# Merging two 128-column projections of an attention layer into one, with SBUF copies behind it, and multiplying Wv by Wo on the chip

**Trace summary.** The page is one execution under the profiler, slowest core; times in us unless marked ns, Lnnn a source line. Parts: engine busy times, 40 slices in busy tenths (PEclk is TensorE's granted clock), DMA queues, the critical chain, the costliest instruction groups (busy, mean ns, idle before and its releaser), DMA issues.

```text
span 1201.5 us, 17631 instructions; the slowest of 8 cores (1188.5 to 1201.5 us)
## 1 busy us (share of the span) xinstructions
PE 985.4 (82%) x5748; PEld 767.6 (64%) x5748; DVE 967.1 (80%) x3650; ACT 688.9 (57%) x1031; POOL 136.7 (11%) x259
## 2 busy tenths in 40 slices
PE   2789999999999989989889998565655438898997
PEld 2588898999889877767667775323434324555554
DVE  1599999889898877898889889869999678877751
ACT  1488888888788877767767774123222022444443
POOL 0000000000000000122213112114334040000000
PEclk9999999999999999989999999677777558788887
DMA  5000000000000000000000000100000000000000
GB/s 120 18 1 1 1 2 1 1 1 1 1 1 1 1 1 1 1 1 1 2 1 1 1 1 1 18 10 1 1 1 1 0 1 1 1 1 1 1 6 12
DMA packets 21528, 6.53 MB, mean 5 GB/s; under 512 B 16099, under 2 KB 21310, under 8 KB 21438
## 3 DMA queue, kind: packets, MB, share of 16 engines
q1 hardware_dynamic: 20134, 4.31, 1.9%
q10 hardware_dynamic: 1304, 1.11, 0.3%
HBM read 4.89 MB, written 0.52 MB: 5 GB/s over the span
## 4 chain that ended last, share of the span: by engine, by line
PE 44%; DVE 42%; issue 5%; ACT 5%; SPq 2%; POOL 1%; DMA 0%; DVEq 0%; ACTq 0%
PE ps L1411 37%; DVE rings L1052 6%; PE ps L1601 6%; DVE stage L1138 3%; DVE rings L1049 3%; DVE pt_rest L1066 3%; DVE top L1119 3%; DVE sims L1116 2%; DVE stage L1339 2%; DVE best L1136 2%; DVE sims L1095 2%; DVE top L1091 1%; ACT pt_high L670 1%; PE ps L1450 1%; POOL stage L597 1%
## 5 line engine op out<-in xcount | busy, mean ns | idle before, releaser
L1052 DVE CUSTOM_DVE_ANT_0 rings<-rings 114x1025 f32<-114x1025 f32 x144 | 178.5, 1240 | 5.0
L670 ACT ACTIVATE rings<-ps 114x1026 f32<-114x1026 f32 (+1 forms) x146 | 150.0, 1027 | 40.0 <-PE ps L1450 24.1
L761 ACT ACTIVATE rings<-rings,rowmax 114x1025 f32<-114x1025 f32 x144 | 165.5, 1150 | 6.1 <-DVE rowmax L1052 5.9
L1601 PE MATMUL ps<-ident,rings 114*114 114x114 f32 x1296 | 151.2, 262 | 6.2 <-DVE pt_rest L1066 4.0
L1601 PEld LDWEIGHTS ps<-ident,rings 114*114 114x114 f32 x1296 | 135.2, 135 | 29.2 <-issue 19.9
L1411 PE MATMUL ps<-pt_whole,v_whole 114*128 114x342 f32 x432 | 137.1, 453 | 0.0
L858 ACT ACTIVATE big<-ps 114x684 f32<-114x684 f32 (+1 forms) x108 | 75.5, 739 | 102.4 <-PE ps L1411 101.4
L1339 DVE TENSOR_REDUCE stage<-ps 114x1 f32<-114x342 f32 (+1 forms) x216 | 99.2, 508 | 35.6 <-PE ps L1411 35.4
L597 POOL TENSOR_TENSOR stage<-top 114x16 f32<-114x16 f32 (+5 forms) x144 | 41.2, 324 | 671.5 <-DVE top L1099 588.9
L1411 PE MATMUL ps<-k_high,q_parts 128*114 128x342 f32 x432 | 111.0, 366 | 1.6 <-DVE k_rest L1025 1.1
L1066 DVE TENSOR_TENSOR pt_rest<-ps,pt_high 114x1026 fp32r<-114x1026 f32 x72 | 88.2, 1226 | 23.1 <-ACT pt_high L670 22.2
(11 more groups left out here) (259 smaller groups left out, 1856.0 us busy)
## 6 DMA issues: line engine op xcount, KB each, us to landing
base<-in_position_table SPq DMA_DIRECT2D x1, 513.0 KB
w_v<-in_L_attn_Wv ACTq DMA_DIRECT2D x1, 512.0 KB
w_o<-in_L_attn_Wo ACTq DMA_DIRECT2D x1, 512.0 KB
w_q<-in_L_attn_Wq SPq DMA_DIRECT2D x2, 256.0 KB
w_k<-in_L_attn_Wk SPq DMA_DIRECT2D x2, 256.0 KB
routes<-in_L_ffn_W_q SPq DMA_DIRECT2D x2, 256.0 KB
routes<-in_L_ffn_wk SPq DMA_DIRECT2D x24, 8.0 KB, 1.8
routes<-in_L_ffn_wv SPq DMA_DIRECT2D x24, 8.0 KB, 1.8
```

Of the source, the lines that this page charges most:

```text
L670: return nc.scalar.activation(dst, src, ACT.Copy)
L761: nc.scalar.activation(mring[:, u % 3, 0:SEQ], mring[:, u % 3, 0:SEQ], ACT.Exp, bias=rowmax[:, u % UNITS:u % UNITS + 1], scale=-1.0, accum ...
L1052: nc.vector.tensor_tensor_reduce(out=mring[:, s % 3, 0:SEQ], in0=ring[:, s % 3, 0:SEQ], in1=mring[:, s % 3, 0:SEQ], scale=-1.0 / math.sqrt ...
L1601: last = nc.tensor.transpose(ps[0:T, at:at + T], mring[:, u % 3, T * kt:T * (kt + 1)], ident[0:T, 0:T])
```

**Starting point.**

| | before |
|---|---|
| median of 3 runs | 1203.1 us (1202.92 to 1205.15) |
| the profiled execution | 1203.68 us |
| its span on the slowest core | 1201.5 us (8 cores: 1188.5 to 1201.5) |
| TensorE (PE) busy | 985.4 us (82%) |
| TensorE weight loads (PEld) busy | 767.6 us (64%) |
| VectorE (DVE) busy | 967.1 us (80%) |
| ScalarE (ACT) busy | 688.9 us (57%) |
| GpSimd (POOL) busy | 136.7 us (11%) |

**Task.**

```python
def _L0_attn_ref(x, Wq, Wk, Wv, Wo, bo, gamma, beta):
    K, H = (64, 8)                      # D = 128
    q = (x @ Wq).reshape(b, s, H, K)
    k = (x @ Wk).reshape(b, s, H, K)
    v = (x @ Wv).reshape(b, s, H, D)
    scores = jnp.einsum('bqhk,bshk->hbqs', q, k) / np.sqrt(K)
    scores = jnp.where(scores == 0, jnp.float32(-1e9), scores)
    att = jax.nn.softmax(scores, axis=-1)
    o = jnp.einsum('hbqs,bshd->bqhd', att, v).reshape(b, s, H * D)
    o = o @ Wo + bo
    y = o + x
    ...                                 # layer norm of y, gamma, beta
```

**Change tried.** Three things are changed. q and k of a head come from one projection with a 128-column weight (k in rows 0 to 63, q in rows 64 to 127), so a head has three such jobs, in slots 1, 2 and 4 of nine, where it had six; each is split once into a high part and a rest. Six SBUF-to-SBUF DMAs for each head, 64 partitions x 1026 float32 each, then put the parts where the score matmuls want them. In the scores the roles are exchanged (k high and k rest are stacked, and q high and q rest are held twice), and their number and size stay. Last, Wv and Wo are multiplied head by head at the start (eight transposes and eight matmuls, jobs of the kind "m"), so that v is already projected by Wo, and the output projection of a tile becomes a plain transpose.

```diff
-    jobs = [(-1, 0, kind, 0, c) for kind in "qk" for c in range(NC)]
+    jobs = [(-1, 0, "p", 0, c) for c in range(NC)] + [(-1, 0, "m", 0, c) for c in range(4)]
...
-            if r % 3 != 0:
-                n = 2 * (r // 3) + r % 3 - 1
-                jobs.append((s, 0, "qk"[n // 3], head + 1, n % 3))
+            if r in PAIR_SLOTS:                       # (1, 2, 4)
+                jobs.append((s, 0, "p", head + 1, PAIR_SLOTS.index(r)))
...
-            for twice in range(2):
-                for dst, src in ((w_q0, Wq), (w_k0, Wk)):
-                    load(dst[:, :, K0 * twice:K0 * (twice + 1)], src.rearrange("m (h d) -> m h d", h=H0))
+            for n, src in enumerate((Wk, Wq)):
+                load(w_kq0[:, :, K0 * n:K0 * (n + 1)], src.rearrange("m (h d) -> m h d", h=H0))
...
+            def move_parts(head):
+                low, high = slice(0, K0), slice(K0, 2 * K0)
+                sp.wait_ge(rest_done, splits_before(last_job("p", head)) + 1)
+                if head >= 2:
+                    sp.wait_ge(score_ps, NT * (head - 1))
+                for dst, rows, src, from_rows in ((k_both, low, kq_high, low), (k_both, high, kq_rest, low),
+                                                  (q_high, low, kq_high, high), (q_high, high, kq_high, high),
+                                                  (q_rest, low, kq_rest, high), (q_rest, high, kq_rest, high)):
+                    sp.dma_start(dst[rows, head % 2, :].bitcast(FP32),
+                                 src[from_rows, :].bitcast(FP32)).then_inc(moved, 16)
...
                     else:                             # ScalarE: the high part
-                        dst = q_parts if kind == "q" else k_high
-                        copy(dst[:, head % 2, CH * c:CH * (c + 1)], bank[:, 0:CH]).then_inc(high_done, 1)
+                        if c == 0 and head:
+                            act.wait_ge(moved, 16 * MOVES * head)
+                        copy(kq_high[:, CH * c:CH * (c + 1)], bank[:, 0:CH]).then_inc(high_done, 1)
...
                     else:                             # VectorE: the rest
-                        rows = slice(K0, 2 * K0) if kind == "q" else slice(0, 2 * K0)
-                        src = (q_parts if kind == "q" else k_high)[rows, head % 2, part]
-                        dst = (q_parts if kind == "q" else k_rest)[rows, head % 2, part]
-                        whole = bank[rows, 0:CH]
+                        src, dst, whole = kq_high[:, part], kq_rest[:, part], bank[:, 0:CH]
...
+            def fuse_weights(i, c):
+                if c == 2:
+                    pe_.wait_ge(fuse_sb, 2)
+                first = job_bank(i) * BANK
+                for n in range(4):
+                    hh = 4 * (c % 2) + n
+                    dst = ps[:, first + n * D:first + (n + 1) * D]
+                    if c < 2:
+                        last = nc.tensor.transpose(dst, w_vo[:, hh, :], ident[:])
+                    else:
+                        last = mm(dst, w_vT[:, hh, :], w_o0[:, hh, :])
+                last.then_inc(fuse_ps, 1)
...
-                            last = mm(dst, xnT[:, T * t:T * (t + 1)], w_v0[:, D * (head % H0):D * (head % H0 + 1)])
+                            if (head, c, j) == (0, 0, 0):
+                                pe_.wait_ge(fuse_sb, 4)
+                            last = mm(dst, xnT[:, T * t:T * (t + 1)], w_vo[:, head % H0, :])
                         else:
-                            last = mm(dst, oT[:, c % 2, T * j:T * (j + 1)], w_o0[:, head % H0, :])
-                    if kind in "qk":
-                        w = w_q0 if kind == "q" else w_k0
-                        last = mm(bank[:, 0:CH], w[:, head % H0, :], xnT[:, CH * c:CH * (c + 1)])
+                            last = nc.tensor.transpose(dst, oT[:, c % 2, T * j:T * (j + 1)], ident[:])
+                    if kind == "p":
+                        last = mm(bank[:, 0:CH], w_kq0[:, head % H0, :], xnT[:, CH * c:CH * (c + 1)])
...
-                        if t == 0 and head:
-                            pe_.wait_ge(rest_done, splits_through("k", head))
-                        for n, k_part in enumerate((k_high, k_rest)):
+                        if t == 0:
+                            pe_.wait_ge(moved, 16 * MOVES * (head + 1))
+                        for n, q_part in enumerate((q_high, q_rest)):
                             for c in range(NC):
-                                last = mm(ps[0:T, c * BANK:c * BANK + CH], q_parts[:, head % 2, T * t:T * (t + 1)],
-                                          k_part[:, head % 2, CH * c:CH * (c + 1)], start=(n == 0), stop=(n == 1))
+                                last = mm(ps[0:T, c * BANK:c * BANK + CH], q_part[:, head % 2, T * t:T * (t + 1)],
+                                          k_both[:, head % 2, CH * c:CH * (c + 1)], start=(n == 0), stop=(n == 1))
```

More of the change, by code:

```diff
@@ L66 @@
 HIDDEN_STEP = 3
+PAIR_SLOTS = (1, 2, 4)
+MOVES = 6
 WHOLE_HEADS = range(H0, IMAGES * H0)
@@ L127 @@
 JOBS = lookahead_jobs()
+FIRST_JOBS = sum(job[0] < 0 for job in JOBS)
 def ring_items():
@@ L186, in is_split @@
 def is_split(job):
-    return job[2] in "qk" or (job[2] == "v" and job[3] not in WHOLE_HEADS)
+    return job[2] == "p" or (job[2] == "v" and job[3] not in WHOLE_HEADS)
 def projections_before(i):
-    return sum(job[2] in "qkv" for job in JOBS[:i])
+    return sum(job[2] in "pv" for job in JOBS[:i])
 def split_units(n):
@@ L211, in job_bank @@
 def job_bank(i):
-    return i if i < 2 * NC else 7
+    return i if i < FIRST_JOBS else 7
 def vit_kernel(nc, x, cls_tok, W, Wq, Wk, Wv, Wo, bo, gamma, beta, W_q, keys, down, up, qkv,
@@ L244, in vit_kernel @@
         rank = sb("rank", [T, NT])
-        base = sb("base", [T, NT, D])
+        base_ = sb("base", [128, NT, D])
+        base = base_[0:T, :, :]
         w_tok = sb("w_tok", [F, D])
-        w_q0 = sb("w_q0", [D, H0, 2 * K0])
-        w_k0 = sb("w_k0", [D, H0, 2 * K0])
-        w_v0 = sb("w_v0", [D, H0 * D])
+        w_kq0 = sb("w_kq0", [D, H0, 2 * K0])
+        w_vo = sb("w_vo", [D, H0, D])
         w_o0 = sb("w_o0", [D, H0, D])
@@ L304, in vit_kernel @@
         WIDE = 17424
-        arena_words = WIDE + 2 * NT * CH + 4
+        arena_words = WIDE + 2 * NT * CH + 4 + 560
         arena = nc.lookup_mloc(sb("arena", [128, arena_words])).addr
@@ L315, in vit_kernel @@
         big, o = place("big", 0, [128, WIDE])
-        q_parts, o = place("q_parts", 0, [128, 2, SP], FR)
-        k_high, o = place("k_high", o, [128, 2, SP], FR)
-        k_rest, o = place("k_rest", o, [128, 2, SP], FR)
+        q_high, o = place("q_high", 0, [128, 2, SP], FR)
+        q_rest, o = place("q_rest", o, [128, 2, SP], FR)
+        k_both, o = place("k_both", o, [128, 2, SP], FR)
+        kq_rest, o = place("kq_rest", o, [128, SP], FR)
+        kq_high = nc.alloc_sbuf_tensor_at("kq_high", [128, SP], FR, offset=nc.lookup_mloc(base_).addr)
+        w_vT = chosen[:, 0:H0 * D].rearrange("p (h n) -> p h n", h=H0)
         at_v = o
@@ L394, in vit_kernel @@
         rest_done = signal("rest_done")
+        moved = signal("moved")
+        fuse_ps = signal("fuse_ps")
+        fuse_sb = signal("fuse_sb")
         score_ps = signal("score_ps")
@@ L530, in _ @@
             load_late(rb2[:], r_b2.rearrange("(a n) -> a n", a=1))
+            def move_parts(head):
[8 more added lines that the diff above has]
+                                 src[from_rows, :].bitcast(FP32)).then_inc(moved, 16)
+            for head in range(IMAGES * H0):
+                move_parts(head)
             def load_routes():
@@ L721, in high_part @@
                         return
+                    if kind == "m":
+                        act.wait_ge(fuse_ps, c + 1)
+                        dst = (w_vT[:], w_vo[:])[c // 2][:, 4 * (c % 2):4 * (c % 2) + 4, :]
+                        bank = ps[:, job_bank(i) * BANK:(job_bank(i) + 1) * BANK]
+                        copy(dst.rearrange("p h n -> p (h n)"), bank).then_inc(fuse_sb, 1)
+                        return
                     if kind == "s":
@@ L866, in load @@
                 act.dma_start(dst, src).then_inc(loaded, 16)
-            load(w_v0[:], Wv)
+            load(w_vo[:], Wv.rearrange("m (h d) -> m h d", h=H0))
             load(bo_t[:], bass.AP(bo.tensor, 0, [[0, T], [1, D]]))
@@ L1020, in rest @@
                         part = slice(CH * c, CH * (c + 1))
-                        rows = slice(K0, 2 * K0) if kind == "q" else slice(0, 2 * K0)
-                        src = (q_parts if kind == "q" else k_high)[rows, head % 2, part]
-                        dst = (q_parts if kind == "q" else k_rest)[rows, head % 2, part]
-                        whole = bank[rows, 0:CH]
+                        src, dst, whole = kq_high[:, part], kq_rest[:, part], bank[:, 0:CH]
                     nc.vector.tensor_tensor(dst, whole, src.bitcast(FP32), ALU.subtract).then_inc(rest_done, 1)
                 for i in jobs_at(-1, 0):
-                    rest(i)
```

(7 more changed lines are left out.)

**After the run.** Change in run time: -2.6%.

The changed kernel takes 1173.1 us (median of 10 runs), against 1203.4 us for the kernel before beside it; the ratio is 0.974, with a 95% interval of 0.9722 to 0.9758. In some executions the cores of one die ran at a lower granted clock than the others; the ratios and the times of the experiments leave these executions out, and of the kernel with every projection multiplied twice one of four is left. A ratio is the recorded one and need not be the quotient of the two medians beside it.

What follows compares the result with a forecast made beforehand. TensorE was taken to bound the first image's heads and to share the limit with VectorE in the second's. Savings of 20 and 18 us less 4 us at the start gave -34 us, 1169 us, range 1150 to 1188 us.

Steps and rivals of the forecast that it cites:

- the merge of the q and k projections: In the stream, 45 of 90 projections at 0.79 us each go, taking 35 us of work off TensorE.
- The two images: Stream gains: 20 us in the first image's heads, TensorE the limit; 18 us in the second's, VectorE sharing it.
- The weight product: In the stream, 144 output projections of 0.28 us become transposes of 0.12 us and a little more, saving TensorE 22 us.
- The v jobs: In the stream, some of TensorE's 20.4 us of waits before v jobs may go; not in the sum.
- The start: Before the first score at 44.4 us, head 0's six copies, with the weight product beside them, cost 4 us more.
- Later heads' copies: In the stream after head 0, copies have four to five slots of about 4.7 us, which should hide them.
- The way to a slower kernel: At each head's start, late copies leave TensorE waiting some 6 us and the clock falling: 1261 us; chance of slower 0.05.

**Why the prediction was right: the merge, not the product.**

**The total.** The forecast was 1169 us within 1150 to 1188, with a chance of 0.93 for faster; the kernel took 1173.1 us against 1203.4 before, 2.6% less. The direction and the range held. Part of the nearness is luck. The forecast took TensorE's work off the stream (35 us by the merge of the q and k projections, 22 us by the transposes that replace the output projection) and let two thirds of it, 38 us, reach the end. By that rate the merge would give 23 us and the transposes 15. The stream became 35.4 us shorter (from the first of its 144 slots to the last, one slot for each image, head and query tile), of which the merge alone gives 31.4 and the transposes 4.0: the two misses nearly cancel.

**The main cause** is the merge, one projection for q and k instead of two. Half of the q and k projection jobs are gone from the stream: three turns of the one PSUM bank that all such jobs share for each head, where there were six. With the merge and its copies alone, and the output projection left as it was, the kernel took 1181.0 us, 2.3% less than before (ratio 0.9768, 0.9718 to 0.9818), and the stream 661.0 us instead of 692.4. With the merged projections multiplied twice and their rests (what VectorE subtracts once ScalarE has copied the high part) subtracted twice the whole change took 1201.9 us and its stream 683.6 us instead of 657.0: three quarters of the 35.4 us that the stream had gained went away again. That is strong for work as the cause, but not the whole proof: the work went back into the slots of the three jobs that are left, and not into those from which the merge took it, and the second multiplications gave TensorE only 27 of its 35 us. What is left, 9 us, holds the product of Wv and Wo, worth 4.0 us beside the merge; no run splits the other 5 us among those 8 us of TensorE's work, ScalarE's copies and the fewer turns of the job bank.

**The two images.** Forecast were 20 us less in the heads of the first image (0 to 7) and 18 in those of the second (8 to 15); measured were 20.5 and 14.3. The sum was right for heads 0 to 7, but not its reason. The prediction called TensorE the limit there, with 49.4 of 50 us busy. A busy share of 98% did not make it so: with 0.67 us a head taken from TensorE by the weight product alone, head 3 stayed at 38.1 us. The slots of a head do not all wait for the same engine: 23 us of VectorE work put back over the stream cost it 12.7 us, and 27 us of TensorE work cost 15.7. Of the two heads looked at, only head 8, where the float32 pass begins and VectorE works for 28 of 35 us, followed TensorE, which was busy throughout (38.4 us before, 37.6 with the product alone, 36.3 with the merge alone, 35.4 with both, 37.1 with the second multiplications on top).

**The weight product.** Wv times Wo is made once, so that the output projection becomes a transpose. Its worth is the term that failed. The prediction priced that transpose at a 114-row transpose's 0.12 us and a little more, and took 22 us off TensorE. The transpose of 128 rows measured 0.17 us against 0.28, so 16 us came off, and little of them reached the end: with the product alone heads 0 to 7 took 320.0 us against 319.6 before and the kernel was no faster (ratio 1.002, 0.9983 to 1.0057, with the clock at 0.77 to 0.83 from 550 to 700 us in its profile, which hides what heads 8 to 15 may have won), and on top of the merge it shortened the stream by 4.0 us (661.0 to 657.0).

**The v jobs.** A head's three v projections stand in the last three of its nine slots (6 to 8). That their wait behind a k job in the same slot would go was right: TensorE's wait for a rest of k ahead of them fell from 7.1 to 1.1 us over the stream, though their waits in all fell only from 20.4 to 18.0, as those for VectorE's sums into `xn` and `y` grew. The prediction left this out of its sum although it is a large part of the gain: in head 3 the time from slot 6 to 7 and from 7 to 8 fell from 4.76 and 4.74 us to 4.17 and 3.89. But moving the jobs away does not pay by itself: with all six of the kernel before in the first six slots, and the work unchanged, these two intervals fell as far and the kernel took 1245.8 us, 3.35% more than before, as two others grew by 1.3 to 1.5 us each. In those a q or k job stood ahead of an output job; the other order was not tried.

**The start.** The copies of head 0 were expected to cost 4 us; they cost 7.2 (first slot at 54.5 us, 47.3 before). This term was mis-sized: six copies of 262,656 bytes, issued from 42.2 us on, keep all 16 DMA engines busy from 44 to 50 us at 193 to 238 GB/s, and TensorE's first score starts at 52.0 us. The weight product is hidden behind them (the first slot is at 54.6 us without it); alone, it put the first slot off by 1.7 us. Later heads' copies have their slots to land in and cost nothing that the page shows: all of TensorE's idle time for them is the 6.4 us of the first head.

**The way to a slower kernel** that the prediction named, copies landing later than their slots allow in every head, did not happen.

**What to carry to other kernels.**

Where several engines take turns in fixed slots, price a change slot by slot: find the slots that hold the removed job and what they wait for, since an engine busy for 98% of a stage need not be what the stage waits for. Removing a whole job (matmul, copy out, subtraction, turn of the bank) paid here; making a job cheaper on one engine pays only in the slots in which that engine comes last. When work is put back as a test, measure how much came back: a repeated matmul added 0.59 us of busy time where a first one takes 0.77. For copies between SBUF tiles count the bytes of the first round, which nothing hides, at the rate that the DMA engines show when all are busy.

**What the runs showed of the hardware that was not expected.**

- Six SBUF-to-SBUF copies of 64 partitions with rows of 4104 bytes moved 193 to 238 GB/s with all 16 DMA engines busy, and a head's 1.58 MB took almost 10 us from the first issue until the first score.
- A float32 transpose of 128 partitions x 114 columns cost TensorE 24.2 / 144 = 0.17 us in its groups of three, where 114 x 114 in groups of nine cost 0.12 us.
- TensorE's granted clock was 0.50 of full speed, its 1.2 GHz level, from the end of one idle stretch of 6.4 us on, and the first three score matmuls took 1.20 us instead of the 0.73 that they took before.
- With the weight product alone the granted clock was 0.77 to 0.83 on all cores in each 50 us window from 550 to 700 us, inside the second image's heads, where the kernel before shows 0.93 to 1.00.
